# Cross-attention and a routed MoE on one core: routing done per batch during attention, notes scattered to expert places in DRAM, two lead tiles of expert 0 begun early, the first layer norm's scaling on ScalarE

## The chip, the cores and the metric

The kernel runs on 1 core of one Trainium2 chip. The metric is the device time in microseconds (us); lower is better. In the text PE is TensorE, and ScalarE, VectorE, GpSimd and SyncE are the ACT, DVE, POOL and SP of the rows.

## What is computed

Four batches of 512 rows with 512 columns, all float32:

```python
x = x + xattn(layernorm(x), ctx, mask)           # softmax(q @ ctx.T / sqrt(512)) @ ctx, ctx 512 x 512 a batch
h = layernorm(x).reshape(2048, 512)
logits = h @ router_weight.T                     # 8 experts
top_vals, top_idx = top_k(logits, 2)
gates = softmax(top_vals)                        # the two add up to 1
y = sum over experts e of gate_e * ((silu(a) * b) @ w_out[e].T)   # a, b = halves of h @ w_in[e].T, 1024 each
x = x + y + bias
```

## The kernel before

**Attention.** There are 16 row tiles of 128 rows, four a batch. Tile n = 4b + j has a slot. In slot n PE transposes the normalised rows of tile n+1 (`rows_turn`), makes the scores of tile n, transposes the probabilities of n-1 (`probs_turn`) and makes the readout of n-2 (`read`). Every product of 32-bit values is three matmuls, as each operand is split into a high part (a copy on ScalarE) and a low part (a subtract on VectorE or GpSimd). VectorE normalises the rows of n+2 (L925), takes the row maxima, the low parts and the residual with its statistics; ScalarE makes exponentials, square roots and high parts. The square root of a batch's variances comes once a batch, in the slot j = 2 (`root_in`, `root`, `root_out`), and ScalarE loads a table whenever it goes from exponential to square root or back. In slot j = 3 of batch b the rows of batch b-1, normalised a second time by ScalarE (`normalise2`, L720), are transposed, copied (`rows2_copy`, L727) and multiplied with the router (`logits`, L541). SyncE stores them to `xn_rows` in DRAM. GpSimd makes low parts of the context (`ctx_lo`, L352), adds the bias to `resid` (L360) and stores it to `out` as a base. Batches 1 and 2 are one loop body.

**Routing.** When all logits are there, VectorE makes the two largest of every row, ranks (with PE), slots, one-hot tables, and from them with 32 matmuls (L606) each slot's token and gate, then the plan of the tiles. A tile is 128 slots of one expert; the plan's rows tell each engine its expert, whether it differs from the last (changed), whether another is to be loaded and whether the tile is live. `keep_clock` are PE matmuls whose output nobody reads.

**Expert loop.** A tile gathers its 128 rows (L412), transposes them (`x_turn`), and per quarter c of the hidden width does `up(t, c)` (12 matmuls, L626), `silu` (L826), `product` (L1176), `g_turn`, `g_hi`, `g_lo` (L1180), `down(t, c)` (6 matmuls, L644). The loop body starts with `up(t, 1)` and ends with `up(t+1, 0)` and `down(t, 3)`. `y_out` (L1188) scales by the gate, and GpSimd adds the result to `out` by an indirect DMA (L458). Where the expert changes, new weights are split: `win_hi`, `wout_hi` on ScalarE (L756), `win_lo` on VectorE (L1162), `wout_lo` on GpSimd (L396).

Each engine runs its own instructions in the order written; the order is written out by hand, and semaphores join the engines.

## Time and profile before

| | |
|---|---|
| median of 3 runs | 859.76 us (859.4 to 862.01) |
| profiled execution, span | 860.2 us |
| PE busy | 802.8 us, 93% |
| VectorE busy | 396.0 us, 46% |
| ScalarE busy | 318.6 us, 37% |
| GpSimd busy | 323.7 us, 38% |
| PE's granted clock, mean over the span | 0.968 of full |

The profiled execution's own time is its span of 860.2 us. Busy time is the time in which an instruction of the engine ran. A granted clock of 1.00 is 2.4 GHz, 0.50 is 1.2 GHz.

### The profile page before, as it was taken

What the parts mean: (1) busy time and instruction counts of PE and PEld (TensorE: products, weight loads), DVE (VectorE), ACT (ScalarE), POOL (GpSimd) and SP (SyncE); (2) the same over time, 40 slices, a digit from 0 to 9 for tenths busy, and PEclk for the clock granted to TensorE, in tenths of its full rate; (3) what the DMA queues carried; (4) which work ended last, traced back from release to release, by engine and by line L of the source; (5) the groups of instructions that cost most, each with busy time, mean ns of one, the idle gap of its engine ahead of it and who ended that gap; (6) DMA issues with size and microseconds to landing.
All of it is one profiled execution on the core that took longest, in us unless ns stands there. A gap on an engine that the chain in (4) does not pass through costs nothing.

```text
span 860.2 us, 17726 instructions
## 1 busy us (share of the span) xinstructions
PE 802.8 (93%) x3892; PEld 659.5 (77%) x3893; DVE 396.0 (46%) x826; ACT 318.6 (37%) x780; POOL 323.7 (38%) x371
## 2 busy tenths in 40 slices
PE   5899999349999999999999999999999999999993
PEld 5778788248888888888888888888888888888882
DVE  4786774995222723263452272222362227226321
ACT  3555647203222622262352262222352226226321
POOL 4335253724112551246272254112173126414621
PEclk9999999759999999999999999999999999999997
DMA  8523453403611281119145128111136122811211
GB/s 279 182 90 131 156 214 123 171 0 106 250 24 24 72 286 32 24 24 329 24 178 176 26 85 279 24 24 28 33 134 219 24 32 92 267 24 24 36 25 24
DMA packets 28512, 92.48 MB, mean 108 GB/s; under 512 B 3344, under 2 KB 3344, under 8 KB 24400
## 3 DMA queue, kind: packets, MB, share of 16 engines
...
q8 instruction: 6, 0.10, 0.0%
q14 instruction: 10, 0.08, 0.0%
...
## 4 chain that ended last, share of the span: by engine, by line
PE 85%; DVE 6%; issue 2%; POOL 1%; ACT 0%; DVEq 0%; ACTq 0%; POOLq 0%
PE bank L626 46%; PE bank L644 23%; PE bank L484 7%; PE bank L526 4%; PE bank L509 3%; PE bank L541 1%; DVE work L1070 1%; POOL wout L422 1%; DVE bn L890 0%; DVE resid L964 0%; PE bank L606 0%; DVE bn L968 0%; DVE probs L1152 0%; DVE rows L925 0%; DVE wout L1113 0%
## 5 line engine op out<-in xcount | busy, mean ns | idle before, releaser
L626 PE MATMUL bank<-win,rowsT 128*128 128x512 f32 x1740 | 430.4, 397 | 0.9 <-DVE rowsT L1170 0.9
L626 PEld LDWEIGHTS bank<-win,rowsT 128*128 128x128 f32 x1740 | 318.5, 188 | 64.2 <-DVE rowsT L1170 1.1
L644 PE MATMUL bank<-wout,gT 128*128 128x512 f32 x864 | 222.4, 399 | 0.0
L1176 DVE TENSOR_TENSOR work<-bank,work 128x256 f32<-128x256 f32 x145 | 61.3, 423 | 282.4 <-ACT work L826 277.3
L644 PEld LDWEIGHTS bank<-wout,gT 128*128 128x128 f32 x864 | 154.1, 188 | 33.1 <-DVE gT L1180 6.0
L826 ACT ACTIVATE work<-bank 128x256 f32<-128x256 f32 x145 | 56.0, 386 | 321.1 <-PE bank L626 321.1
L407 POOL COPY sink_pool<-ones 128x1 f32<-128x1 f32 x119 | 21.9, 188 | 284.7 <-ACT sink_act L811 280.8
L396 POOL TENSOR_TENSOR wout<-raw_out,wout 128x1024 fp32r<-128x1024 f32 x30 | 94.0, 3150 | 33.3 <-ACT wout L756 28.4
L1180 DVE TENSOR_TENSOR gT<-bank,gT 128x256 fp32r<-128x256 f32 x144 | 60.0, 417 | 60.4 <-ACT gT L831 60.4
L1162 DVE TENSOR_TENSOR win<-raw_in,win 128x2048 fp32r<-128x2048 f32 x28 | 72.7, 2596 | 22.7 <-ACT win L756 22.7
L831 ACT ACTIVATE gT<-bank 128x256 fp32r<-128x256 f32 x144 | 54.9, 381 | 71.5 <-PE bank L484 71.5
L458 POOL DMA_INDIRECT out<-probs,idx_to x36 | 57.4, 1595 | 55.1 <-DVE probs L1188 48.8
L352 POOL TENSOR_TENSOR win<-raw_in,win 128x512 f32 (+1 forms) x30 | 39.3, 1336 | 62.6 <-ACT win L685 62.5
L756 ACT ACTIVATE win<-raw_in 128x2048 fp32r<-128x2048 f32 x32 | 61.3, 1916 | 3.0 <-issue 3.0
L484 PE MATMUL bank<-ident,work 128*128 128x128 f32 x288 | 54.7, 271 | 0.0
L484 PEld LDWEIGHTS bank<-ident,work 128*128 128x128 f32 x288 | 40.0, 139 | 18.8
L412 POOL DMA_INDIRECT rows<-xn_rows,idx x38 | 38.3, 1009 | 33.1 <-POOL idx L447 30.8
L526 PE MATMUL bank<-win,wout 128*128 128x512 f32 (+1 forms) x192 | 49.7, 409 | 0.1
L811 ACT COPY sink_act<-ones 128x1 f32<-128x1 f32 x239 | 38.8, 190 | 26.3 <-issue 23.6
L509 PE MATMUL bank<-win,rowsT 128*128 128x512 f32 (+1 forms) x192 | 47.6, 397 | 0.0
L484 PE MATMUL bank<-ident,rows 128*128 128x128 f32 x220 | 33.9, 277 | 9.7 <-DVE rows L925 4.6
L509 PEld LDWEIGHTS bank<-win,rowsT 128*128 128x128 f32 x192 | 36.9, 192 | 7.8
...
## 6 DMA issues: line engine op xcount, KB each, us to landing
raw_in<-w_in SPq DMA_DIRECT2D x152, 1024.0 KB
raw_out<-w_out SPq DMA_DIRECT2D x152, 512.0 KB
...
```

The costliest lines, as they stand in the source:

```text
L396: return pool.tensor_tensor(wout[:, LO, c, :], raw_out[:, c, :], wout[:, HI, c, :], ALU.subtract)
L458: pool.indirect_dma_start(out, bass.IndirectOffsetOnAxis(idx_to[:], 0), probs[:, 0, :], None, compute_op=ALU.add).then_inc(y_added, 16)
L484: mm = pe.transpose(dst[:, k * P:(k + 1) * P], src[:, k * P:(k + 1) * P], ident[:])
L509: mm = pe.matmul(b_scores[j % 2][:], rowsT[j % 2][:, s, k, :], ctx_part(par, 0, v, k), start=False, stop=(m == 3 * KD))
L526: mm = pe.matmul(b_read[:], probsT[j % 2][:, s, k, :], ctx_part(par, 1, v, k), start=(m == 0), stop=(m == 3 * KM - 1))
L626: mm = pe.matmul(b_h[c][:], rowsT[0][:, s, k, :], win[:, v, c, k * CF:(k + 1) * CF], start=(m == 0), stop=(m == 3 * KD - 1))
L644: mm = pe.matmul(b_y[:], gT[c % 2][:, s, k, :], wout[:, v, c, k * D:(k + 1) * D], start=(c == 0 and m == 0), stop=(c == CHUNKS - 1 and m = ...
L756: return act.activation(dst[:, HI, c, :], raw[:, c, :], ACT.Copy)
L826: act.activation(silus[c % 2], b_h[c][:, 0:CG], ACT.Silu).then_inc(silu_done, 1)
L1162: dve.tensor_tensor(win[:, LO, c, :], raw_in[:, c, :], win[:, HI, c, :], ALU.subtract).then_inc(win_ready[c], 1)
L1176: dve.tensor_tensor(gated[c % 2], b_h[c][:, CG:CF], silus[c % 2], ALU.mult).then_inc(g_done, 1)
L1180: dve.tensor_tensor(gT[c % 2][:, LO, :, :].rearrange("p k q -> p (k q)"), b_gT[c % 2][:, 0:CG], gT[c % 2][:, HI, :, :].rearrange("p k q -> ...
```

## The change

- LN1's scaling (`normalise`) moves from VectorE to ScalarE, between `probs_hi` and `exps` of a slot.
- The router's work is done per batch: for batches 0 and 1 in slots j = 0, 1 of batches 2 and 3, for batch 2 and 3 among the first lead tile's work. The large one-hot tables and the 32 matmuls go.
- Each row's notes (token, gate, target; 12 bytes for each of its two experts) are scattered by GpSimd, 8 indirect DMAs a batch, to a place in DRAM that belongs to its expert. SyncE loads all notes back in one DMA before the loop. The plan tells each tile its place.
- Two tiles of expert 0 (lead) take their rows from batches 0 and 1. They start before attention's last read; the first is written out by hand between the router's last steps.
- The base in `out` is stored by SyncE without the bias; `y_out` adds the bias and then scales by the gate (the gates add up to 1).
- Batches are written out one after the other, with no loop. Where the expert doesn't change, the splits are skipped. `keep_clock` stays only at the start.

The diff, cut to its core (indented less; one removed line stands for GpSimd's bias and base):

```diff
+def store_base(b):
+    sp.wait_ge(resid_done, TB * b + TB + 2)
+    sp.dma_start(out_tiles[:, TB * b:TB * b + TB, :], resid[:, TB * b:TB * b + TB, :]).then_inc(out_based[b], 16)
+def store_rows(b):
+    for i in range(2):
+        sp.wait_ge(rows2_ready, TB * b + 2 * i + 2)
+        sp.dma_start(xn_tiles[:, TB * b + 2 * i:TB * b + 2 * i + 2, :], rows2[b][:, 2 * i:2 * i + 2, :]).then_inc(xn_stored[b], 16)
...
+        sp.wait_ge(rows2T_done, TB + 2)
+        for c in range(CHUNKS):
+            load_wout(c, 0)
+    if b:
+        store_base(b - 1)
+        store_rows(b - 1)
+sp.wait_ge(scattered[0], 16 * TOP_K * TB)
+sp.wait_ge(scattered[1], 16 * TOP_K * TB)
+sp.dma_start(lead_notes[:], notes_all[:, 0:LEAD, :]).then_inc(lead_in, 16)
+store_base(B - 1)
+sp.wait_ge(out_based[B - 2], 16)
+sp.wait_ge(rows2_ready, TB * (B - 1))
+sp.dma_start(bias_bc, bias.to_broadcast((P, D))).then_inc(bias_in, 16)
+store_rows(B - 1)
+for c in range(CHUNKS):
+    sp.wait_ge(win_ready[c], 1)
+    sp.wait_ge(wout_ready[c], 1)
+    load_win(c, 1)
+    load_wout(c, 1)
+sp.wait_ge(scattered[2], 16 * TOP_K * TB)
...
-def base_out(b):
...
+def scatter(b):
+    pool.wait_ge(routed, b + 1)
+    pool.wait_ge(blank_in, 16)
+    for j in range(TB):
+        for c in range(TOP_K):
+            pool.indirect_dma_start(notes_dram, bass.IndirectOffsetOnAxis(places_i[:, b, c, j:j + 1], 0),
+                                    to_note[:, TB * b + j, c, :], None).then_inc(scattered[b], 16)
...
+for b in range(B):
+    for j in range(TB):
+        for piece in ctx_pieces(b, j):
+            ctx_lo(*piece)
+        if j == 2 and b >= 2:
+            scatter(b - 2)
...
+def next_rows(t):
+    pool.wait_ge(gathered, 16 * t)
+    pool.sem_inc(order, 1)
+    pool.tensor_copy(idx, notes[:, bass.ds(place_at_tile(pool, t), 1), TOKEN]).then_inc(idx_ready, 1)
+    pool.wait_ge(idx_ready, t - 1)
+    pool.sem_inc(order, 1)
+    gather(t, xn_dram)
+def gather_lead(t):
+    pool.wait_ge(xT_done, t)
+    pool.indirect_dma_start(xrow, None, xn_dram[0:2 * TB * P, :],
+                            bass.IndirectOffsetOnAxis(lead_notes[:, t, TOKEN:TOKEN + 1], 0)).then_inc(gathered, 16)
+pool.wait_ge(lead_in, 16)
+for b in range(2):
+    pool.wait_ge(xn_stored[b], 32)
+pool.wait_ge(rowsT_done, TT + 1)
+gather_lead(0)
+pool.wait_ge(scores_done, TT + 2)
+pool.wait_ge(win_hi[1], 1)
+win_lo_of(1).then_inc(win_ready[1], 1)
+pool.wait_ge(wout_hi[0], 1)
+wout_lo_of(0).then_inc(wout_ready[0], 1)
+pool.wait_ge(gathered, 16)
+gather_lead(1)
+scatter(2)
+pool.wait_ge(wout_hi[1], 1)
+wout_lo_of(1).then_inc(wout_ready[1], 1)
+scatter(3)
...
+def add_y(t, lead=False):
+    pool.wait_ge(y_added, 16 * t + 16)
+    target = lead_notes[:, t, TARGET:TARGET + 1] if lead else notes[:, bass.ds(place_at_tile(pool, t), 1), TARGET]
+    pool.tensor_copy(idx_to, target).then_inc(idx_to_ready, 1)
+    pool.wait_ge(idx_to_ready, t + 1)
+    pool.sem_inc(order, 1)
+    pool.wait_ge(y_scaled, t + 1)
+    pool.sem_inc(order, 1)
+    pool.indirect_dma_start(out, bass.IndirectOffsetOnAxis(idx_to, 0), probs[:, 1, :], None,
+                            compute_op=ALU.add).then_inc(y_added, 16)
...
+pool.wait_ge(plan_ready, 1)
+pool.wait_ge(notes_in, 16)
+for b in range(2, B):
+    pool.wait_ge(xn_stored[b], 32)
+next_rows(2)
+for b in range(B):
+    pool.wait_ge(out_based[b], 16)
+add_y(0, lead=True)
+next_rows(3)
+splits(1)
...
+def rank(b):
+    pe.wait_ge(counted, b + 1)
+    to = b_route(b)[:, RANK_AT:RANK_AT + E * TB]
+    pe.matmul(to, not_earlier[:], both_et.rearrange("p e t -> p (e t)"), start=True, stop=False)
+    pe.matmul(to, ones[:], upto[:, b % 2, :, :].rearrange("p e t -> p (e t)"), start=False, stop=True)
+    pe.matmul(b_route(b)[:, TOTAL_AT:TOTAL_AT + E], ones[:], upto[:, b % 2, :, TB - 1], start=True, stop=True).then_inc(ranked, 1)
...
+    if b >= 2 and j == 1:
+        rank(b - 2)
...
+probs_turn(TT - 1)
+read(TT - 2)
+x_turn(0)
+read(TT - 1)
+rows2_turn(B - 1, 0)
+rows2_turn(B - 1, 1)
+up(0, 0, 0)
+rank(B - 2)
+logits(B - 1, 0)
+logits(B - 1, 1)
+up(0, 1, 0)
+rows2_turn(B - 1, 2)
+rows2_turn(B - 1, 3)
+g_turn(0, 0)
+up(0, 2, 0)
+logits(B - 1, 2)
+logits(B - 1, 3)
+g_turn(0, 1)
+pe.wait_ge(rank_taken, B - 1)
+down(0, 0, 0)
+up(0, 3, 0)
+rank(B - 1)
+g_turn(0, 2)
+down(0, 1, 0)
+x_turn(1)
+down(0, 2, 0)
+g_turn(0, 3)
+up(1, 0, 0)
+down(0, 3, 0)
+pe.wait_ge(plan_ready, 1)
+tile(1, 0, expert_at_tile(pe, 2))
+with pe.Fori(LEAD, LEAD + SLOT_TILES) as t:
+    live = flag_at_tile(pe, LIVE, t)
+    with pe.If(live != 0):
+        tile(t, expert_at_tile(pe, t), expert_at_tile(pe, t + 1))
...
+def normalise(n):
+    b, j = n // TB, n % TB
+    act.wait_ge(rstd_ready, 2 * b + 2)
+    act.wait_ge(rowsT_done, n + 1)
+    act.activation(rows[:, n % 2, :], at(resid, n), ACT.Identity, bias=shift[:, TB + j:TB + j + 1],
+                   scale=rstd[:, TB + j:TB + j + 1]).then_inc(rows_ready, 1)
...
+    if n + 2 < TT:
+        normalise(n + 2)
+    exps(n, j)
+    if b >= 2 and j == 1:
+        gate_exps(b - 2)
...
+for n in range(TT):
+    slot(n // TB, n % TB)
+    if n == TT - 2:
+        first_win_hi(0)
+        first_win_hi(1)
+first_win_hi(2)
+first_win_hi(3)
+act.wait_ge(scores_done, TT + 2)
+for c in (2, 3):
...
+probs_hi(TT - 1)
+act.wait_ge(scores_done, TT + 2)
+x_hi(0)
+gate_exps(B - 2)
+root(B + 1, EARLY)
+normalise2(B - 1, 0)
+normalise2(B - 1, 1)
+act.wait_ge(read_done, TT + 2)
+first_wout_hi(0)
+rows2_copy(B - 1, 0)
+rows2_copy(B - 1, 1)
+root(B + 2, LATE)
+normalise2(B - 1, 2)
+normalise2(B - 1, 3)
+silu(0, 0)
+first_wout_hi(1)
+silu(0, 1)
+g_hi(0, 0)
+rows2_copy(B - 1, 2)
+rows2_copy(B - 1, 3)
+silu(0, 2)
+g_hi(0, 1)
+gate_exps(B - 1)
+silu(0, 3)
+g_hi(0, 2)
+act.wait_ge(h_ready, 4)
+x_hi(1)
+g_hi(0, 3)
...
+def route_first(b):
+    dve.wait_ge(logits_done, TB * b + TB + 2)
+    step(dve.tensor_copy(lg_et, b_route(b)[:, 0:TB * E].rearrange("p (t e) -> p e t", e=E)))
+    pick(lg_et, top_et[:, 0, :, :], first1, max1)
+    step(dve.scalar_tensor_tensor(out=masked_et, in0=top_et[:, 0, :, :], scalar=LOWEST, in1=lg_et,
+                                  op0=ALU.mult, op1=ALU.add))
+def route_second(b):
+    pick(masked_et, top_et[:, 1, :, :], first2, max2)
+    dve.tensor_tensor(gate_in, max2, max1, ALU.subtract).then_inc(gate_asked, 1)
...
+def route_count(b):
+    up_now = upto[:, b % 2, :, :]
+    step(dve.tensor_tensor(both_et, top_et[:, 0, :, :], top_et[:, 1, :, :], ALU.add))
+    scan = dve.tensor_tensor_scan(up_now.rearrange("p e t -> p (e t)"), not_first[:].rearrange("p e t -> p (e t)"),
+                                  both_et.rearrange("p e t -> p (e t)"), 0.0, ALU.mult, ALU.add)
+    if b == 0:
+        scan.then_inc(counted, 1)
+    else:
+        step(scan)
+        dve.tensor_tensor(up_now, up_now, per_expert(upto[:, (b - 1) % 2, :, TB - 1]), ALU.add).then_inc(counted, 1)
+def route_gates(b):
+    dve.wait_ge(gate_given, b + 1)
+    step(dve.tensor_scalar(gate_sum, gate_ex, 1.0, None, ALU.add))
+    step(dve.reciprocal(to_note_f[:, TB * b:TB * b + TB, 0, GATE], gate_sum))
+    step(dve.tensor_tensor(to_note_f[:, TB * b:TB * b + TB, 1, GATE], to_note_f[:, TB * b:TB * b + TB, 0, GATE], gate_ex, ALU.mult))
+def route_slots(b):
+    dve.wait_ge(ranked, b + 1)
+    if b == 1 or b == B - 1:
+        step(dve.tensor_copy(totals[:], b_route(b)[:, TOTAL_AT:TOTAL_AT + E]))
+    ranks = b_route(b)[:, RANK_AT:RANK_AT + E * TB].rearrange("p (e t) -> p e t", e=E)
+    dve.tensor_tensor(slot_et, ranks, per_expert((expert_at if b < 2 else expert_at2)[:]), ALU.add).then_inc(rank_taken, 1)
+    dve.wait_ge(rank_taken, b + 1)
+    step(dve.tensor_tensor(picked[:], top_et, slot_et.unsqueeze(1).to_broadcast((P, TOP_K, E, TB)), ALU.mult))
+    step(dve.tensor_reduce(slots[:], picked[:].rearrange("p c e t -> p c t e"), AX, ALU.add))
+    step(dve.tensor_copy(slots_i[:], slots[:]))
+    step(dve.tensor_scalar(halves_i[:], slots_i[:], 7, None, ALU.arith_shift_right))
+    step(dve.tensor_copy(halves[:], halves_i[:]))
+    step(dve.tensor_scalar(slots[:], slots[:], float(PLACES), None, ALU.mult))
+    dve.scalar_tensor_tensor(out=places_i[:, b, :, :], in0=halves[:], scalar=1.0 - P * PLACES, in1=slots[:],
+                             op0=ALU.mult, op1=ALU.add).then_inc(routed, 1)
+def lead_plan():
+    step(dve.tensor_scalar(lead_rows, totals[:, 0:1], float(LEAD * P), None, ALU.min))
+    step(dve.tensor_scalar(lead_count[:], is_first[:], lead_rows, None, ALU.mult))
+    step(dve.scalar_tensor_tensor(out=expert_at2[:], in0=is_first[:], scalar=float(LEAD * P), in1=expert_at[:],
+                                  op0=ALU.mult, op1=ALU.add))
+    step(dve.tensor_tensor(expert_at2[:], expert_at2[:], lead_count[:], ALU.subtract))
...
+    if b >= 2:
+        if j == 0:
+            route_first(b - 2)
+            route_second(b - 2)
+            route_count(b - 2)
+        if j == 1:
+            route_gates(b - 2)
+            route_slots(b - 2)
+        if j == 2 and b == 3:
+            lead_plan()
...
+def y_out(t, lead=False):
+    dve.wait_ge(y_part, 4 * t + CHUNKS + 2)
+    dve.sem_inc(order, 1)
+    dve.tensor_tensor(probs[:, 0, :], b_y[:], bias_bc, ALU.add).then_inc(y_copied, 1)
+    dve.wait_ge(y_added, 16 * t + 16)
+    dve.sem_inc(order, 1)
+    dve.wait_ge(y_copied, t + 2)
+    dve.sem_inc(order, 1)
+    gate = lead_notes_f[:, t, GATE:GATE + 1] if lead else notes_f[:, bass.ds(place_at_tile(dve, t), 1), GATE]
+    dve.tensor_scalar(probs[:, 1, :], probs[:, 0, :], gate, None, ALU.mult).then_inc(y_scaled, 1)
...
+first_win_lo(0)
+route_first(B - 2)
+probs_lo(TT - 1)
+route_second(B - 2)
+dve.wait_ge(mv2_done, TT - 2)
+root_in(B + 1, EARLY)
+x_lo(0)
+root_out(B + 1, EARLY)
+residual(TT - 2)
+route_count(B - 2)
+residual(TT - 1)
+dve.wait_ge(mv2_done, TT)
+root_in(B + 2, LATE)
+route_gates(B - 2)
+root_out(B + 2, LATE)
+first_win_lo(2)
+route_slots(B - 2)
+product(0, 0)
+product(0, 1)
+g_lo(0, 0)
+first_win_lo(3)
+product(0, 2)
+route_first(B - 1)
+g_lo(0, 1)
+route_second(B - 1)
+route_count(B - 1)
+product(0, 3)
+route_gates(B - 1)
+route_slots(B - 1)
+g_lo(0, 2)
+first_wout_lo(2)
+x_lo(1)
+g_lo(0, 3)
+first_wout_lo(3)
+plan_runs()
+product(1, 0)
+dve.wait_ge(bias_in, 16)
+dve.wait_ge(lead_in, 16)
+y_out(0, lead=True)
+plan_tiles()
+plan_out()
+dve.wait_ge(plan_ready, 1)
+dve.wait_ge(notes_in, 16)
+tile(1, lead=True)
+with dve.Fori(LEAD, LEAD + SLOT_TILES) as t:
+    live = flag_at_tile(dve, LIVE, t)
+    with dve.If(live != 0):
+        tile(t)
```

## Rows read from the trace of the kernel before

**Rows 1.** Stretches: span, busy (instructions) by engine, granted clock, DMA share, GB/s.
```profile
84.60:96.70 12.10, 11.09 (x55) 8.83 (x53) 10.61 (x28) 6.17 (x10) 4.85 (x4) 1.00 0.50 173
129.50:141.70 12.20, 11.95 (x80) 10.53 (x79) 5.19 (x12) 7.88 (x14) 5.84 (x5) 1.00 0.41 153
158.30:201.60 43.30, 15.60 (x80) 14.99 (x81) 39.02 (x63) 7.34 (x13) 22.99 (x12) 0.57 0.23 79
204.40:847.10 642.70, 642.60 (x3025) 522.89 (x3024) 243.42 (x507) 221.83 (x616) 230.20 (x290) 1.00 0.33 98
```
**Rows 2.** Chain of waits at both ends of the expert loop: start, us, what.
```profile
201.60 5.74 PE bank L626 x24
...
842.89 2.75 PE bank L626 x12
845.64 1.37 PE bank L644 x6
```
**Rows 3.** Timeline: small VectorE operations of the routing (start, us, instruction).
```profile
161.01 0.37 DVE L1072 TENSOR_REDUCE rows<-work 128x16 f32<-128x128 f32 x1
...
177.36 0.18 DVE L1104 CAST slots_i<-slots 128x32 int32<-128x32 f32 x1
```
**Rows 4.** Timeline, slots 10 and 11: the normalise of tile 12, and PE's wait.
```profile
96.06 0.55 DVE L925 TENSOR_SCALAR rows<-resid,mvs,rstd 128x512 f32 x1 [0.24 <-DVE shift L917]
...
96.73 0.65 PE L484 MATMUL bank<-ident,rows 128*128 128x128 f32 x4 [1.05 <-DVE rows L925]
```
**Rows 5.** Timeline of ScalarE, slots 14 and 15 and behind.
```profile
124.16 1.28 ACT L681 ACT_TABLE_LOAD   x1
...
125.45 0.21 ACT L681 ACTIVATE ve<-ve 128x4 f32<-128x4 f32 x1
...
133.12 1.08 ACT L727 ACTIVATE raw_out<-bank 128x512 f32<-128x512 f32 x2 [2.04 <-PE bank L484]
...
140.01 1.91 ACT L756 ACTIVATE win<-raw_in 128x2048 fp32r<-128x2048 f32 x1
```
**Rows 6.** Timeline behind attention: GpSimd's subtracts and VectorE beside them.
```profile
162.26 8.95 POOL L392 TENSOR_TENSOR win<-raw_in,win 128x2048 fp32r<-128x2048 f32 x2
162.46 8.91 DVE L1070 TENSOR_TENSOR work<-work,rows 128x128 f32<-128x128 f32 x1
```
**Rows 7.** Timeline of PE: the last logits of slot 15.
```profile
139.69 1.95 PE L541 MATMUL bank<-router,raw_out 128*128 128x8 f32 x16 [0.25 <-ACT raw_out L727]
```
**Rows 8.** Stretches of PE alone: span, busy, granted clock, DMA share, GB/s.
```profile
142.80:146.00 3.20, 3.20 (x9) 0.50 0.00 0
...
193.00:197.90 4.90, 4.90 (x26) 0.56 0.18 53
```
**Rows 9.** The page's groups: busy us, mean ns of one, idle time before.
```profile
L1180 DVE TENSOR_TENSOR gT<-bank,gT 128x256 fp32r<-128x256 f32 x144 | 60.0, 417 | 60.4 <-ACT gT L831 60.4
L1162 DVE TENSOR_TENSOR win<-raw_in,win 128x2048 fp32r<-128x2048 f32 x28 | 72.7, 2596 | 22.7 <-ACT win L756 22.7
```
**Rows 10.** Timeline at the plan's end: GpSimd's subtract, VectorE's last step, ScalarE's first.
```profile
196.12 2.36 POOL L396 TENSOR_TENSOR wout<-raw_out,wout 128x1024 fp32r<-128x1024 f32 x1
...
199.03 0.14 DVE L1155 CAST in_use<-rows 1x1 int32<-1x1 f32 x1
...
200.13 0.19 ACT L811 COPY sink_act<-ones 128x1 f32<-128x1 f32 x1 [2.74 <-DVE in_use L1155]
```
**Rows 11.** Timeline: the last result's scaling.
```profile
847.34 0.75 DVE L1188 TENSOR_SCALAR probs<-bank,gate_of 128x512 f32<-128x512 f32 x1 [0.74 <-PE bank L644]
```
**Rows 12.** By tile: GpSimd's indirect DMAs, ns min/median/max, and us to landing.
```profile
L412 POOL DMA_INDIRECT rows<-xn_rows,idx x38: 982/1006/1070, 195.0 to 837.9; - x38
DMA to landing us min/median/max: 3.2/3.4/7.1
...
L458 POOL DMA_INDIRECT out<-probs,idx_to x36: 1576/1595/1622, 224.5 to 848.9; - x36
DMA to landing us min/median/max: 4.6/4.9/10.6
```

966 lines of the change are left out of this document (399 added, 567 removed).

## The prediction

> **What bounds the kernel now.** I read the stretches table first, then the two ends of the expert loop in the chain of waits, then the timelines of the engines between. The span falls into three parts. In the expert loop, from 204.4 to 847.1, PE is busy 642.6 of 642.7 us [rows 1]: nothing beside it matters there. In attention PE is nearly full, but VectorE is not far behind: 10.6 of 12.1 us in the stretch from 84.6 [rows 1]. Between them, from 158.3 to 201.6, PE is busy 15.6 of 43.3 us, at the lower clock for most of it, and VectorE 39.0 [rows 1]: this is the routing of all 16 tiles at once. The gap is what the change can win; the loop is what stays.
>
> A tile is bound by PE alone. up(0,0) and up(0,1) are 24 matmuls from 201.60 in 5.74 us, so up(0,1), where the loop body begins, starts at 204.5; the last down ends at 847.0 [rows 2]. 36 tiles: 642.5 / 36 = 17.85 us each. An up is 2.75 us and a down 1.37 [rows 2]; what is left, 17.85 - 11.0 - 5.5 = 1.35, is 12 transposes at 0.11.
>
> **Number of tiles.** The reference's own inputs give the experts 557, 582, 342, 411, 801, 614, 495 and 294 rows: 36 tiles. In batches 0 and 1 expert 0 has 277, over the 256 that two lead tiles hold, so both are full, its rest is 301 rows in 3 tiles, and the sum stays 2 + 34 = 36. The loop after costs what it does now per tile: VectorE gets one more 0.75 us instruction (the bias) where it is under half busy. So all depends on when up(1,1), the first matmul behind the plan, starts, against 204.5 + 17.85 = 222.3, the time at which the kernel before has as many tiles left.
>
> **Batch 2: routing of batch 0 in attention.** A small VectorE instruction costs 0.18 us at 32 elements and 0.37 for a reduction of 128 [rows 3]; each waits for the one before, so with the gap I take 0.23 a step (0.20 to 0.27). Slot 8 gains route_first, route_second and route_count, 15 steps, 3.4 us; slot 9 gains route_gates and route_slots, 11 steps, 2.5. VectorE has no room for them: in the stretch from 84.6 to 96.7, from that slot's statistics to the normalise of row tile 12, it is idle 1.5 us [rows 1], and PE stands waiting 1.05 us for that normalise at its end [rows 4]. So 5.9 us go on PE's path nearly whole. The normalise that leaves VectorE gives back 0.55, but comes back on ScalarE with 0.76, behind the same root. On ScalarE the exponential's table load, 1.28 us [rows 5], was done while it waited for VectorE; now normalise(12) stands ahead of it and waits for the root, so the load comes after it. That, and what is queued behind it (exps, normalise2, the copies that the router's matmuls wait for), I put at 1.4. Batch 2: 5.9 + 0.2 + 1.4 = 7.5 us later. Below: 0, if the steps fill VectorE's idle time in other slots. Above: 10, if GpSimd's ctx_lo blocks them too.
>
> That block is real here: a VectorE operation of 128x128 with both inputs in SBUF took 8.91 us, exactly while GpSimd ran two subtracts [rows 6]. The biases that GpSimd added to resid go, so in attention I count it at nothing, and in the tail below with 2.2 us once.
>
> **Batch 3.** It has no statistics of a next batch, so the steps fit better; I take 1.8 us. But ScalarE now does first_win_hi(0) and (1), 1.91 us each, ahead of slot 15, and rows2_copy, which came at 133.12 as soon as its transposes were there [rows 5], comes behind them; PE's logits(2,0) wait. Of 3.8 us some 3.8 show, as PE has only one transpose group left to do. Batch 3: 5.6 (0 to 7). Slot 15, which ended at 141.6 [rows 7], now ends at 154.7.
>
> **The tail, from slot 15's end to up(1,1).** Each stretch below goes by the queue that ends last.
> (a) To the residual of tile 14, which frees the bank of the last read: ScalarE has four more splits (2 x 1.91 for win, 2 x 1.0 for wout, half the size) in front of probs_hi(15); then probs_lo, route_second's 6 steps, the gates' exponential, a table load of 1.28 and root, root_out, x_lo, residual. ScalarE begins them 1.5 us before the slot's end, 5.9 + 0.6 - 1.5 = 5.0; the rest is 0.7 + 1.4 + 1.7 + 1.2 + 1.2 = 6.2, and 0.4 for GpSimd's win_lo(1): 11.6 us. x_turn(0) and the gather lie beside it.
> (b) PE from there: read(15) after 8 us of idling. PE, hardly used in the gap before, worked from 193.0 to 197.9 at a mean clock of 0.56 [rows 8], so read(15) is 4.4 us instead of 2.8. Then up(0,0) to up(0,2), 8.3; four logits groups, 3.9; rank 0.7; 20 transposes 2.2. Together 19.5. After such small matmuls before, the clock stood at 1.2 GHz for 3.2 us with PE busy [rows 8]; I add 2.5 for one or two of those.
> (c) VectorE from the last logits: route_first 1.6, g_lo 0.4 [rows 9], route_second 1.4, GpSimd's wout_lo(1) in its way 2.2 of 2.36 [rows 10]; on ScalarE the table of silu is loaded again behind the exponential, 1.3 + 0.6; product 0.4, gates and slots 2.6, g_lo 0.4, wout_lo(2) 1.1; PE's down(0,2) and transposes 1.6; g_hi, g_lo 0.8, wout_lo(3) 1.1; plan_runs 1.9, product 0.4, y_out 1.6, plan_tiles 2.2, plan_out 1.7 (21 steps: 17 small at 0.23 or a little less, four of 300 to 350 elements, estimated at 0.5 from the two sizes in [rows 3]). Sum 23.3.
> (d) From plan_ready to an instruction that uses a register loaded from the plan: in_use ends at 199.17 and ScalarE starts at 200.13 [rows 10], 1.0. PE has stood for 6 us: 2.0 for its clock.
> Sum: 154.7 + 11.6 + 19.5 + 2.5 + 23.3 + 3.0 = 214.6, against 222.3: 7.7 us won. win_lo (2.6 us [rows 9], less when alone) is hidden behind PE in (b); if PE were quick it would cost 1 to 2.
>
> On table loads the row says that the activation follows the load at once: load at 124.16 for 1.28, activation at 125.45 [rows 5]. The Trainium skill, "ScalarE: Activation LUTs", section What ACT_TABLE_LOAD costs, says that each switch of set costs a drain beside the load, 2.66 us together. By it the three switches on the path would make the time 4 us more. The trace disagrees, and its 1.28 stands in the sum.
>
> **The end.** After the last down now one VectorE instruction of 0.75 us stands before the add [rows 11]. It becomes two, with a register load between them: +1.0 (0.6 to 1.7).
> So the execution is 860.2 - 7.7 + 1.0 = 853.5. The median of the runs is 859.76, 0.4 under this execution's span: **853 us**. The unknown parts (tail +-5, attention -13 to +4) give this case 846 to 859.
>
> **Notes through DRAM, unseen in the trace.** Eight scatters a batch on GpSimd. A gather of the same form holds GpSimd 1.0 us, and lands 3.4 after its start; an add holds it 1.6 and takes 4.9 [rows 12]. I take 1.0, the gather's, as both only move. Below: 0.5. Above: 2.5, an estimate half again over the add, as each write is 12 bytes and goes to DRAM. At 1.0, scatter(1) ends 9 us ahead of slot 15's end; its landing, the load of the lead notes (about 2) and the gather take as long, and PE comes to x_turn(0) 3 us later. scatter(3) can start with route_slots(3), 13 us before plan_ready, and ends 5 before it; landing, the load of the notes, idx and the gather of tile 2 make 3.4 + 2.1 + 2.0 + 3.4 = 11, and x_turn(2) is 7.3 to 9.3 us behind up(1,1), 8.3 to 10.3 behind plan_ready: 2 to 4 us to spare.
>
> **Rivals.**
> Routing hides in attention. If the 5.9 us and the steps of batch 3 go into idle time of later slots, and only the splits show, the 13 us become 2 to 4: 853 - 10 = 843. For it: in slot 15 VectorE is busy only 5.2 of 12.2 us [rows 1]. Against: the steps don't stand there but ahead of the chain in [rows 4], which has no slack and has PE waiting at its end.
> The notes end last (slower). With s per scatter, scatter(2) stands before wout_lo(1), which down(0,1) waits for, and scatter(3) before the gather of tile 2. At s = 1.6 the loss is about 1.5; at 2.5, scatter(2) makes down(0,1) and all behind it 8 to 9 us late, and tile 2's rows are 5 late beyond: 853 + 13 = 866. From about 1.9 on it takes the whole gain. For it: the add's 1.6, and rows of 12 bytes. Against: the gather's 1.0. The Trainium skill, "DMA: Bandwidth & Descriptors" (section Specifications), puts 512 bytes as the least for full rate, with a read-modify-write below; by it the scatters land later, in this rival's direction. No row of before shows such a write.
> PE's clock (slower). If PE stays at 1.2 GHz through (b) and the first downs, the 15 us that I counted at full clock double less the 2.5 allowed: 853 + 12 = 865. For it: PE stops at every step of the tail, and even a busy stretch fell once [rows 8]. Against: that one was back after 3.2 us.
>
> **Chances.** My forecast 0.57, hiding 0.16, notes 0.13, clock 0.10, anything else 0.04. What a measurement of this kernel can tell from no change is 0.3%, 2.6 us: 857.2 to 862.3. Of the forecast's 0.57 some 0.08 lie above 857. Faster: 0.49 + 0.16 + 0.02 = 0.67; same 0.08 + 0.05 = 0.13; slower 0.20. Range: 841 to 867.
>
> **What would show it.** PE's transposes of row tile 12, now at 96.73 [rows 4], at 102 to 103, and the last logits of slot 15, now at 139.69 [rows 7], at 152 to 153: right for attention; under 4 us late, the first rival. The first matmul behind plan_ready between 210 and 218. GpSimd's scatters at 1.0 each; at 2 or more the second rival. Granted clock under 0.8 over the tail would be the third. The loop's tiles still 17.85 apart: if they are not, the prediction is wrong in a part that I took as fixed.

## The result and the profile after

The kernel after takes 907.28 us (median; 905.21 to 908.09) against 860.49 for the kernel before (the three runs above and one more): a ratio of 1.0531, 95% interval 1.0507 to 1.0554. It is slower by 5.3%, and it lies far outside the range of 841 to 867. The profiled execution has a span of 905.8 us.

The first view to read is the stretches: the two spans of attention that [rows 1] show of before, then the tail, then the loop from up(1,1) to the last down. Columns as in [rows 1].

```profile
84.60:96.70 12.10, 11.48 (x59) 9.11 (x57) 11.10 (x39) 5.68 (x11) 2.55 (x2) 1.00 0.46 173
129.50:141.70 12.20, 11.35 (x62) 9.45 (x61) 10.83 (x40) 9.28 (x14) 5.18 (x6) 1.00 0.80 294
...
160.00:210.45 50.45, 37.41 (x168) 30.55 (x169) 33.42 (x103) 16.87 (x28) 24.01 (x19) 0.77 0.50 178
210.45:888.40 677.95, 646.02 (x2940) 515.37 (x2940) 246.38 (x411) 191.08 (x371) 211.50 (x171) 0.98 0.30 84
```

up(1,1) starts at 210.45, where the kernel before had as many tiles left at 222.3. So at that point the kernel after is ahead by 11.9 us. Then 35 tiles take 677.9 us where they took 624.7, and PE, which was busy 642.6 of 642.7 us in the loop [rows 1], is now idle for 31.9 us of it. So the loop costs 53.2 us more; 4.2 more are lost behind it (the last down ends at 888.4 of 905.8, before at 847.0 of 860.2), and the rest of the kernel wins 11.9.

The second view is the distance from one tile's transposes of x to the next, read from PE's timeline. Before, all are 17.81 to 17.89. After, a tile whose expert stays takes 17.97, and the seven tiles in which the expert changes take 23.8 to 24.4, with 18.0 to 18.9 for the tile behind each. A change costs about 6.7 us, seven of them 47, and 0.13 on each of the 34 distances 4.4: 51.4 of the 53.2 us. The other 1.8 are the first matmuls behind up(1,1)'s start, at a lower clock (4.57 us for 2.75).

The third view is PE's waits inside the loop (engine line waited for: us in total, times, longest). Before it has no row at all. After:

```profile
PE bank L495 <- DVE work L1165: 28.4, 7, 4.1
PE bank L634 <- DVE gT L1169: 3.5, 7, 0.5
```

L1165 is the product of up's halves, which VectorE makes for PE's transposes. Where does it come late? The timeline of one change tells. First VectorE and PE of the kernel before (start us, us, instruction), where L1176 is the product, L1188 the scaling of the tile's result and L1162 win_lo:

```profile
292.07 2.29 DVE L1162 TENSOR_TENSOR win<-raw_in,win 128x2048 fp32r<-128x2048 f32 x1 [1.38 <-ACT win L756]
294.28 0.42 DVE L1176 TENSOR_TENSOR work<-bank,work 128x256 f32<-128x256 f32 x1
294.62 0.74 DVE L1188 TENSOR_SCALAR probs<-bank,gate_of 128x512 f32<-128x512 f32 x1
295.27 3.52 DVE L1162 TENSOR_TENSOR win<-raw_in,win 128x2048 fp32r<-128x2048 f32 x1
298.72 0.41 DVE L1176 TENSOR_TENSOR work<-bank,work 128x256 f32<-128x256 f32 x1
...
299.45 0.38 PE L484 MATMUL bank<-ident,work 128*128 128x128 f32 x2
...
292.07:299.13 7.06, 7.06 (x34) 5.83 (x33) 7.06 (x6) 5.62 (x8) 6.06 (x2) 1.00 0.11 22
```

The last row is the stretch table for these seven microseconds: VectorE is busy 7.06 of 7.06. The product ends at 299.13 and PE takes it at 299.45. VectorE, 0.38 busy over the loop, has 0.3 us of slack at the one place that counts. Now the kernel after at its change (L1137 win_lo, L1175 and L1181 the two operations of y_out, L1165 the product, L402 GpSimd's wout_lo):

```profile
284.19 10.44 POOL L402 TENSOR_TENSOR wout<-raw_out,wout 128x1024 fp32r<-128x1024 f32 x3 [8.03 <-ACT wout L759]
...
285.42 0.42 DVE L1165 TENSOR_TENSOR work<-bank,work 128x256 f32<-128x256 f32 x1
286.23 3.69 DVE L1137 TENSOR_TENSOR win<-raw_in,win 128x2048 fp32r<-128x2048 f32 x1 [0.40 <-ACT win L759]
289.84 0.68 DVE L1175 TENSOR_TENSOR probs<-bank,resid 128x512 f32<-128x512 f32 x1
291.51 0.91 DVE L1181 TENSOR_SCALAR probs<-probs,notes_sb 128x512 f32<-128x512 f32 x1 [0.99 <-DVE probs L1175]
294.21 0.42 DVE L1165 TENSOR_TENSOR work<-bank,work 128x256 f32<-128x256 f32 x1 [1.79 <-issue]
...
294.69 0.44 PE L495 MATMUL bank<-ident,work 128*128 128x128 f32 x2 [4.04 <-DVE work L1165]
295.02 2.32 PE L634 MATMUL bank<-wout,gT 128*128 128x512 f32 x6
```

Product to product was 4.4 us and is 8.8: win_lo 3.69, the bias 0.68, 0.99 of standing before the gate (the place of the gate in the notes is loaded into a register there), the gate 0.91, and then 1.79 of issue (the loop's own branches and three register loads) with nothing beside it. The register loads are in the trace of VectorE's sequencer (engine operation count: ns least/median/most, start us; L232 loads the gate's place, L235 flags, L229 an expert):

```profile
L232 DVEq TENSOR_LOAD <-plan x1: 312/312/312, 290.8 to 290.8; - x1
L235 DVEq TENSOR_LOAD <-plan x2: 297/302/308, 291.9 to 293.4; - x2
L229 DVEq TENSOR_LOAD <-plan x1: 308/308/308, 292.7 to 292.7; - x1
```

With the register operations beside them they follow each other at 0.7 to 0.8 us. In the kernel before, y_out's 0.74 came first and the long win_lo last, and the loop's two loads there, at 295.80 and 296.59, lie within win_lo's 3.52 us. PE waits 4.04, and its clock falls behind the wait, as it does at all seven changes:

```profile
285.42:294.63 9.21, 5.24 (x24) 3.93 (x22) 6.03 (x7) 3.48 (x6) 9.21 (x4) 1.00 0.58 187
294.69:301.40 6.71, 6.71 (x25) 5.35 (x26) 1.03 (x3) 1.44 (x2) 4.17 (x4) 0.75 0.97 366
```

At a mean clock of 0.75 over 6.71 us of busy PE, 1.7 us are lost. 4.1 + 1.7 + 0.5 (the wait for gT) is 6.3 of the 6.7.

### The profile page after: what moved, and what is told of

It reads as the page before. It is cut to its first block, busy times and chain, and to the rows that moved or that the text cites. A ratio compares the mean times of both kernels' runs of the same rounds, so it can differ in the third digit from the quotient of the medians.

```text
span 905.8 us, 16520 instructions
## 1 busy us (share of the span) xinstructions
PE 822.4 (91%) x3824; PEld 662.3 (73%) x3825; DVE 383.0 (42%) x805; ACT 304.3 (34%) x561; POOL 303.6 (34%) x270
## 4 chain that ended last, share of the span: by engine, by line
PE 69%; DVE 10%; issue 9%; ACT 6%; DVEq 2%; ACTq 1%; DMA 1%; POOL 0%; SPq 0%; POOLq 0%
PE bank L616 34%; PE bank L634 20%; PE bank L495 6%; PE bank L535 4%; ACT win L759 3%; PE bank L518 3%; DVE win L1137 2%; PE bank L554 1%; DMA raw_in<-ctx_cols 1%; DVEq L235 1%; DVE work L1165 1%; DVE probs L1175 1%; DVE gT L1169 1%; DVEq L232 1%; DVE resid L987 1%
## 5 line engine op out<-in xcount | busy, mean ns | idle before, releaser
L616 PE MATMUL bank<-win,rowsT 128*128 128x512 f32 x1740 | 440.1, 403 | 6.3 <-DVE in_use L1099 6.3
L634 PE MATMUL bank<-wout,gT 128*128 128x512 f32 x864 | 233.8, 413 | 6.2 <-DVE gT L1169 3.5
L634 PEld LDWEIGHTS bank<-wout,gT 128*128 128x128 f32 x864 | 159.2, 194 | 43.7 <-DVE gT L1169 11.0
L1165 DVE TENSOR_TENSOR work<-bank,work 128x256 f32<-128x256 f32 x145 | 61.2, 422 | 299.5 <-ACT work L843 228.9
L453 POOL DMA_INDIRECT out<-probs,both_idx x36 | 57.8, 1605 | 258.8 <-DVE probs L1181 251.3
L402 POOL TENSOR_TENSOR wout<-raw_out,wout 128x1024 fp32r<-128x1024 f32 x30 | 94.5, 3170 | 68.0 <-ACT wout L759 67.9
L1137 DVE TENSOR_TENSOR win<-raw_in,win 128x2048 fp32r<-128x2048 f32 x31 | 83.2, 2685 | 24.9 <-ACT win L759 24.9
L495 PE MATMUL bank<-ident,work 128*128 128x128 f32 x288 | 56.4, 278 | 28.4 <-DVE work L1165 28.4
L407 POOL DMA_INDIRECT rows<-xn_rows,both_idx x36 | 44.6, 1238 | 53.0 <-PE bank L495 41.5
L356 POOL TENSOR_TENSOR win<-raw_in,win 128x512 fp32r<-128x512 f32 x30 | 39.4, 1335 | 68.1 <-ACT win L701 68.1
L535 PE MATMUL bank<-win,wout 128*128 128x512 f32 x192 | 53.7, 434 | 7.3 <-DVE resid L987 7.3
L518 PE MATMUL bank<-win,rowsT 128*128 128x512 f32 x192 | 51.0, 419 | 0.0
L535 PEld LDWEIGHTS bank<-win,wout 128*128 128x128 f32 x192 | 38.6, 208 | 15.6 <-issue 7.5
L495 PE MATMUL bank<-ident,rows 128*128 128x128 f32 x212 | 35.6, 295 | 8.2 <-ACT rows L717 8.2
L364 POOL DMA_INDIRECT notes<-to_note,places_i x32 | 33.9, 1059 | 26.1 <-DVE places_i L1058 17.4
```

Of the source, the lines that this page charges most:

```text
L402: return pool.tensor_tensor(wout[:, LO, c, :], raw_out[:, c, :], wout[:, HI, c, :], ALU.subtract)
L453: pool.indirect_dma_start(out, bass.IndirectOffsetOnAxis(idx_to, 0), probs[:, 1, :], None, compute_op=ALU.add).then_inc(y_added, 16)
L495: mm = pe.transpose(dst[:, k * P:(k + 1) * P], src[:, k * P:(k + 1) * P], ident[:])
L518: mm = pe.matmul(b_scores[j % 2][:], rowsT[j % 2][:, s, k, :], ctx_part(b % 2, 0, v, k), start=False, stop=(m == 3 * KD))
L535: mm = pe.matmul(b_read[:], probsT[j % 2][:, s, k, :], ctx_part(b % 2, 1, v, k), start=(m == 0), stop=(m == 3 * KM - 1))
L616: mm = pe.matmul(b_h[c][:], rowsT[0][:, s, k, :], win[:, v, c, k * CF:(k + 1) * CF], start=(m == 0), stop=(m == 3 * KD - 1))
```

## The experiments

Twelve kernels. Unless said otherwise an edit is made on the kernel after. Ratios are to runs of the kernel before taken beside the experiment (medians 861.28 to 862.16 us). "Change" is the distance of x's transposes in a tile in which the expert changes, "stay" that in another.

**e1_yfirst: the order at the end of the loop's body.**

```diff
                 product(t + 1, 0)
-                win_lo(3, next_e, next_changed)
                 y_out(t, lead)
+                win_lo(3, next_e, next_changed)
```

> Only the order at the end of a tile on VectorE changes: y_out(t) before win_lo(3), as in the kernel before. Theory (end-of-tile order: at an expert change win_lo(3) stands ahead of y_out's two operations, and product(t+1,1) comes behind both, 4.0 us late for PE, which then also loses its clock): the 4.1 us waits at the seven changes fall to about 2, as y_out's own chain of 2.9 us is still there but win_lo's 2.3 to 3.7 us hides the loop's control behind it; some 3 to 4 us a change come back: 880 to 887. Rival (the second operation and its waits alone are too long, the order does not matter): 900 or more. Rival (the new weights arrive late): unchanged, 907.

Measured: 883.36 us, 1.0238 of before (1.0197 to 1.0278). Five changes take 21.3, two 22.2 and 22.5, stay 17.97. PE's wait for the product is 15.4 us, where it was 28.4. The order was nearly half of the loss: the 34 distances are 21.0 us shorter, of 47 that the changes cost. Behind a wait of 2.2 us PE's clock fell at only two of the seven changes, and these are the two longer ones. One of each kind (stretches of PE alone):

```profile
291.21:298.10 6.89, 6.89 (x34) 1.00 0.98 381
645.96:652.90 6.94, 6.94 (x28) 0.77 1.02 365
```

**e2_yone: y_out in one operation.** y\*gate + bias/2 (two results per token, so half of the bias each), and the gate's register load moved ahead of the waits.

```diff
+                gate = ... notes_f[:, bass.ds(place_at_tile(dve, t), 1), GATE]
                 dve.wait_ge(y_part, 4 * t + CHUNKS + 2)
-                dve.tensor_tensor(probs[:, 0, :], b_y[:], bias_bc, ALU.add).then_inc(y_copied, 1)
                 dve.wait_ge(y_added, 16 * t + 16)
-                dve.wait_ge(y_copied, t + 2)
-                gate = ... notes_f[:, bass.ds(place_at_tile(dve, t), 1), GATE]
-                dve.tensor_scalar(probs[:, 1, :], probs[:, 0, :], gate, None, ALU.mult).then_inc(y_scaled, 1)
+                dve.scalar_tensor_tensor(out=probs[:, 1, :], in0=b_y[:], scalar=gate, in1=bias_bc,
+                                         op0=ALU.mult, op1=ALU.add).then_inc(y_copied, 1)
```

> y_out is one operation, (y times gate) plus half the bias, with its register load ahead of the waits; order as in the changed kernel, win_lo(3) first. The two experts of a row each add half the bias, so the sum is the same. Theory (order): about 2 us of the 4.1 us wait go at each change (0.48 of the operation, 0.99 between the two, part of the register load), with the clock 3 us: 885 to 893. Rival (the second operation is all of it): the waits are gone, 860 to 865. Rival (weights late): 907. The tail of the program is 0.7 us shorter in any case.

Measured: 869.22 us, 1.0091 (1.0059 to 1.0122). Change 19.45 and 18.17 behind it, stay 17.97; waits 2.3 for the product (0.4 at most) and still 3.5 for gT. The single operation with its load ahead of the waits, and win_lo still ahead of it, takes away 36 of the 47 us (the 34 distances are 35.6 us shorter). This run doesn't part the two. My theory of 885 to 893 missed: the order is not a cost of its own, it counts only while the chain is longer than the slack.

**e3_yboth: both.**

> Both edits together: y_out first, and one operation. Theory: VectorE's end of tile is that of the kernel before, the waits at the seven changes are gone, tiles at a change take 18 us like the others: 47 us less than the changed kernel, 858 to 863. If the waits stay over 1 us each, something else at a change (the splits on ScalarE, the load of weights, the branches) makes them, and the time is over 870.

Measured: 868.55 us, 1.007 (1.0047 to 1.0093): no gain over e2 that this can tell. Change 18.77, but 18.83 behind it, with 1.0 us of PE's issue at up(1) seven times. I had expected 858 to 863 and missed: with the chain short again, something else ends last.

**e4_peloads: PE's register loads.** After has three where before had one (e, next_e, live); two more are added, whose values aren't used.

```diff
                 with pe.If(live != 0):
+                    expert_at_tile(pe, t)
+                    expert_at_tile(pe, t + 1)
                     tile(t, expert_at_tile(pe, t), expert_at_tile(pe, t + 1))
```

> The changed kernel with two register loads more at the start of every iteration on PE (nobody uses them). Theory (PE's register loads at the loop's start show, 0.13 us a tile for two more than before): the period of a tile without a change goes from 17.97 to 18.1 to 18.3, the time up by 4 to 11 us. Rival (the 0.13 us have another cause, such as the skipped branches of the other engines): 17.97 stays.

Measured: 938.55 us, 1.0886 (1.0833 to 1.0939). Stay 19.26: 1.29 more, 0.65 for each load, far above the expectation. The waits say what it is: in a tile that stays no other engine is late, PE's own sequencer is.

```profile
PE bank L616 <- issue: 29.6, 26, 1.3
```

So the step from one load to three in the change took up what slack there was (0.13 a tile), and each further one costs in full.

**e5_peload, e6_otherloads, e7_loads: register loads moved into the middle.** All on e2. e5 loads PE's next_e behind g_turn(t,0); e6 loads ScalarE's values ahead of silu(t,1), and VectorE's behind product(t,1), both of which have slack before the next work; e7 has both.

```diff
-                    tile(t, expert_at_tile(pe, t), expert_at_tile(pe, t + 1))
+                    tile(t, expert_at_tile(pe, t))
...
                 g_turn(t, 0)
+                next_e = expert_at_tile(pe, t + 1)
                 up(t, 2, e)
...
+                next_changed = flag_at_tile(act, CHANGED, t + 1)
+                next_e = expert_at_tile(act, t + 1)
                 silu(t, 1)
                 g_hi(t, 0)
-                next_changed = flag_at_tile(act, CHANGED, t + 1)
-                next_e = expert_at_tile(act, t + 1)
...
-                next_e = expert_at_tile(dve, t + 1)
-                next_changed = flag_at_tile(dve, CHANGED, t + 1)
                 product(t, 1)
+                next_e = expert_at_tile(dve, t + 1)
+                next_changed = flag_at_tile(dve, CHANGED, t + 1)
                 g_lo(t, 0)
```

> On top of the one-operation y_out: PE reads the next tile's expert behind g_turn(t,0), in the middle of the tile, and not at the loop's start. Theory (the 0.13 us more of every tile are the third register load at the loop's start, of which two more cost 1.29 us when added): the period of unchanged tiles falls from 17.97 to 17.84 to 17.86 us, 4 us in all, 865. Rival (the place does not matter, a load costs its 0.65 us wherever it stands): 17.97 or, as it stands between matmuls, up to 18.6; 869 to 890.

Measured: 863.5 us, 1.0017 (1.0001 to 1.0033). Stay 17.84, as before the change; change 19.42.

> On top of the one-operation y_out: ScalarE reads its two registers of a tile ahead of silu(t,1), where it waits for PE anyway, and VectorE behind product(t,1). Theory (at a change the split of the weights starts 0.8 us late against PE since ScalarE reads two registers and not one in front of it, and VectorE's loads stand in front of product(t,1)): the change's remaining excess of 1.7 us falls under 1, both 0.5 and 0.3 us waits of PE go: 863 to 865. Unchanged tiles stay at 17.97. Rival (the excess comes from the branches or GpSimd's subtracts blocking VectorE): 869.

Measured: 865.25 us, 1.0036 (1.0021 to 1.0051). Stay 17.97, change 18.67 and 18.15 behind it.

> Both edits of the two kernels above together. Theory: the gains add, 859 to 861, which is the kernel before again and shows that all of the loop's loss was the end of the tile and the register loads. If it stays over 865, the loop holds a further loss.

Measured: 858.91 us, 0.9965 (0.9948 to 0.9981). Stay 17.84, change 18.67, 17.85 behind it. PE's only wait in the loop is

```profile
PE bank L495 <- DVE work L1166: 3.1, 7, 0.5
```

The two are separate costs: PE's load is paid in every tile, the others' at the changes. With them gone 0.82 us a change is left, of which 0.44 is this wait.

**e12_before_two_ops: one part alone, on the kernel before.** Nothing of the change but a second operation at the end of y_out, no register load between the two, and win_lo(3) still last.

```diff
 dve.tensor_scalar(probs[:, 0, :], b_y[:], col(gate_of, t), None, ALU.mult).then_inc(y_copied, 1)
+dve.wait_ge(y_copied, t + 2)
+dve.tensor_scalar(probs[:, 1, :], probs[:, 0, :], 1.0, None, ALU.mult).then_inc(y_scaled, 1)
```

> The kernel before with only one thing changed: y_out is two operations, the gate's, and then a copy by 1.0 into the other half of the buffer, from which the add goes. No register load between them, win_lo(3) still last. Theory A (a second dependent operation at the loop's end is itself the cost of an expert change): changes grow by 0.7 to 1.2 us each, plus 0.6 at the end: 865 to 869. Theory B (what costs is what the kernel after has beside it: the order with win_lo(3) ahead, and register reads that nothing hides): changes within 0.2 us of now, 860.3 to 862.5.

Measured: 884.66 us, 1.0251 (1.0217 to 1.0286). Theory A's direction, but near five times its size: changes 20.4 to 21.6 and up to 19.1 behind them, 3.9 us for a change. The timeline of a change (L1189 and L1191 the two operations, L1163 win_lo, L1177 the product, L397 GpSimd's wout_lo):

```profile
290.95 10.50 POOL L397 TENSOR_TENSOR wout<-raw_out,wout 128x1024 fp32r<-128x1024 f32 x3 [4.05 <-ACT wout L757]
...
292.49 0.74 DVE L1189 TENSOR_SCALAR probs<-bank,gate_of 128x512 f32<-128x512 f32 x1
293.27 1.53 DVE L1191 TENSOR_SCALAR probs<-probs 128x512 f32<-128x512 f32 x1
294.73 4.48 DVE L1163 TENSOR_TENSOR win<-raw_in,win 128x2048 fp32r<-128x2048 f32 x1
299.13 0.41 DVE L1177 TENSOR_TENSOR work<-bank,work 128x256 f32<-128x256 f32 x1
...
299.60 0.44 PE L485 MATMUL bank<-ident,work 128*128 128x128 f32 x2 [2.10 <-DVE work L1177]
...
314.88 0.43 DVE L1191 TENSOR_SCALAR probs<-probs 128x512 f32<-128x512 f32 x1
```

At 314.88, where no expert changes, the same operation takes 0.43 us. Beside GpSimd's subtracts it takes 1.53, and win_lo 4.48 where it was 3.52. All three have their inputs in SBUF; the first operation, which reads a PSUM bank, is 0.74 in both kernels. So the operation adds 0.4 + 1.1 + 1.0 = 2.5 us at the change. Less the slack of 0.3 it is PE's wait of 2.1, and the clock, which fell behind six of the seven waits, makes it 3.9. The operation takes 1.53 at all seven changes and 0.43 in the 29 other tiles. This is the block of [rows 6], at a place where the prediction didn't look for it. No run took GpSimd's subtracts away: that they are the cause rests on their lying beside it at each change and at no other tile.

The Trainium skill, "SBUF — State Buffer", section SBUF: two separate sides, has a rule for this: VectorE and GpSimd share a pair of SBUF ports as an exclusive lock, which VectorE takes for an operation with two inputs in SBUF (against a GpSimd operation that reads SBUF) or in a mode that uses both ports, and the one that comes second stands for the whole of the other's instruction. The trace agrees in kind: 1.53 against 0.43 beside GpSimd's subtracts, 0.74 both times for the operation that reads PSUM. The second operation has one input in SBUF; in which mode it ran, no row shows.

**e8_winlate: the two splits of win behind slot 15**, on e2.

```diff
-                if n == TT - 2:
-                    first_win_hi(0)
-                    first_win_hi(1)
+            first_win_hi(0)
+            first_win_hi(1)
             first_win_hi(2)
```

> On top of the one-operation y_out: ScalarE's first_win_hi(0) and (1) come behind slot 15, as in the kernel before, and not ahead of it. Theory of the prediction (they hold up rows2_copy and by it PE's router matmuls by 2.7 us, and the clock falls there): the last logits of slot 15 come 2.7 to 4.5 us earlier; the splits now stand in front of probs_hi(15), so that of it 0 to 2 us reach the end: 866 to 869. Rival (they are better where they are, as everything behind slot 15 waits for ScalarE): 871 to 873.

Measured: 865.1 us, 1.0036 (1.002 to 1.0051), 4.1 us under e2, and a little under the 866 to 869 of the expectation. up(1,1) starts at 203.64. Counted from slot 0's scores, slot 15's scores come 117.6 us later, where e2 has 118.2 and the kernel after 119.3, and up(1,1) 69.9 us behind those instead of 73.6 in e2. The second, 3.7 us, is what the splits took in front of rows2_copy. The first is not theirs, as they stand only in slot 14. Over these kernels it goes with PE's clock, which from 66 to 78 us was 0.72 in the kernel after, 0.86 in e2 and here, and 1.00 in e9 (117.0 us); of the 0.6 us against e2 the cause is open.

**e9_all: e7 and e8 together.**

> The kernel after with everything that helped so far: one-operation y_out with its register load ahead of the waits, PE's next expert number read in the middle of the tile, ScalarE's and VectorE's numbers read ahead of work that waits anyway, and the first two splits of win behind slot 15. Theory (loop and tail are separate costs, so the gains add): 858.9 less the 4.1 us that the late splits gave = 854 to 856, PE's first up(1,1) near 203.5, unchanged tiles 17.84, changes 18.7. Rival (the early start was paid back, for example because VectorE's plan ends nearer to the notes' landing and tile 2 comes late): 857 to 859.

Measured: 855.37 us, 0.9928 (0.9901 to 0.9954); span 853.4, up(1,1) at 204.03, stay 17.83, change 18.66. The gains add. This version beats both kernels, the kernel before by 0.7%.

```profile
283.41 0.74 DVE L1178 SCALAR_TENSOR_TENSOR probs<-bank,notes_sb,resid 128x512 f32<-128x512 f32 x1
284.07 0.41 DVE L1165 TENSOR_TENSOR work<-bank,work 128x256 f32<-128x256 f32 x1
```

This is its VectorE at the end of a change, with the order of the kernel after: the product follows y_out with no idle time, where the kernel after had 1.79 us of issue.

**e10_ln_on_vector: LN1's scaling back on VectorE**, on e9.

```diff
-                act.activation(rows[:, n % 2, :], at(resid, n), ACT.Identity, bias=shift[...], scale=rstd[...])
+                dve.tensor_scalar(rows[:, n % 2, :], at(resid, n), mvs[:, TB + j, 0:1], rstd[...], ALU.subtract, ALU.mult)
```

> As e9_all, with the scaling of LN1 back on VectorE (subtract mean, multiply, one operation behind root_out), as in the kernel before. Attention's batches 0 and 1 were 2 to 3.6 us quicker after the change, which the prediction had not. Theory A (that gain is the scaling's move off VectorE): slot 7 starts 2 to 4 us later than in e9_all, slot 11 too, less about 1 us that ScalarE's table order gives back; 856 to 858 in all. Theory B (the gain is GpSimd's bias additions that went, and with them VectorE's blocking): slot 7 starts within 0.7 us of e9_all, and the batch 2 delay shrinks by 1 to 1.6 us, so 853 to 855.

Measured: 854.62 us, 0.991 (0.988 to 0.9941), which can't be told from e9. From slot 0's scores to slot 7's: before 45.8 us, after 42.4, e9 42.4, here 43.1. The kernel of e12, whose attention is that of the kernel before, takes 44.7. So attention won 2.3 to 3.4 us early, and 0.8 of it are the scaling's. The rest went with the rest of the change; GpSimd's bias additions are what I think of, but no run took them alone. From slot 0 to slot 11 it is 82.7 us here and 80.6 in e9. But this isn't shown to be the scaling's: 1.6 of the 2.1 us lie between slots 8 and 9, where PE's clock was 0.79 here and 1.00 in e9, and e8, with the scaling on ScalarE and a clock of 0.81 there, has 81.8. This execution also started slot 0 earlier by 1.5 us, so that up(1,1) comes at 204.79, 0.8 behind e9's. Theory A's 2 to 4 us at slot 7 are out. Theory B is right for slot 7 only if 0.8 counts as its 0.7, and of the gain that it expected in batch 2 nothing shows.

**e11_route0_later: batch 0's routing behind root_out**, on e9.

```diff
+                if b == 2 and j == 2:          # VectorE, behind root_out
+                    route_first(0); route_second(0); route_count(0)
+                if b == 2 and j == 3:
+                    rank(0)                    # PE, at the head of slot 11
```

> As e9_all, with batch 0's routing steps moved in batch 2 from slots 8 and 9 to behind root_out in slot 10 and into slot 11 (first, second, count in slot 10; slots, then gates, in slot 11; PE's rank and GpSimd's scatter(0) move with them). Theory A (the steps cost because they stand ahead of the statistics' chain, root_in to the normalise of row tile 12): row tile 12 comes 3 to 5 us earlier, slot 12 too, 850 to 852 in all. Theory B (VectorE has no room anywhere in batch 2, so the same 26 steps cost the same wherever they stand): slot 13 starts within 1 us of e9_all, 854 to 857.

Measured: 862.52 us, 1.0007 (0.9991 to 1.0023), 7 us slower than e9: both theories missed. The statistics' chain did come early, as A has it: the last operation of root_out starts at 90.74, where it is 96.91 in e9. But PE's rank now stands at the head of slot 11 and waits for the end of the same steps:

```profile
95.86 2.48 POOL L356 TENSOR_TENSOR win<-raw_in,win 128x512 fp32r<-128x512 f32 x2 [6.69 <-ACT win L706]
...
96.03 1.13 DVE L1016 TENSOR_TENSOR tables<-tables,small 128x32 f32<-128x32 f32 x1
97.20 1.19 DVE L1017 TENSOR_TENSOR tables<-tables,falling 128x32 f32<-128x32 f32 x1
...
99.19 0.23 DVE L1035 TENSOR_TENSOR_SCAN upto<-not_first,tables 128x32 f32<-128x32 f32 x1
...
99.47 0.63 PE L563 MATMUL bank<-tables,not_earlier 128*128 128x32 f32 x2 [7.06 <-DVE upto L1035]
```

7.06 us of waiting where e9 waits 4.13 for the scaled rows. Two of the steps take 1.13 and 1.19 instead of 0.19, and they lie just inside GpSimd's two subtracts from 95.86 to 98.34, as in e12. So the chain of waits moved from the normalise to the rank. These 3 us are under half of the 7: another 3.6 are lost between the scores of slots 11 and 15, where PE's rank of batch 1 waits 1.61 and the clock is lower (0.89 for 0.94 from 112 to 142 us); that part was not followed further. That the steps could hide with the rank placed later was not tried, and stays open.

## Why the prediction was wrong

**The step that failed** is one sentence: "The loop after costs what it does now per tile: VectorE gets one more 0.75 us instruction (the bias) where it is under half busy." Under half busy is the mean over 642.7 us [rows 1]. At a change y_out is two operations of 0.68 and 0.91 us, with 0.99 and 1.79 us of standing around them, and the tiles cost 51.4 us more. The last sign that the prediction set for being wrong, tiles that are not 17.85 apart, is the one that came. Four things put the operation on the path:
- At a change VectorE is busy 7.06 of 7.06 us, and its slack is 0.3 us. Any operation there is on PE's path. e12 has a second operation alone: 23.4 us by the medians.
- The second operation reads SBUF, and beside GpSimd it takes 1.53 for 0.43 and lengthens win_lo by 1.0. The prediction read this from [rows 6], and used it for the tail and attention, but not for the loop, in which GpSimd subtracts for 10 us on end at each change.
- The register load between the operations, and the loads and branches at the loop's head, which win_lo no longer hides: e1 (the order), e2 (a single operation with the load ahead of it) and the sequencer's rows.
- The clock behind each wait of 4 us: 0.75 over 6.7 us, seen in the trace and in no run by itself. The prediction allowed for it in the tail only.
The register loads of PE come on top with 0.13 a tile (e5), those of ScalarE and VectorE together with 0.8 a change (e6). For the loop the prediction counted the instructions that compute, and none of the loads, though the diff shows two more for PE in every tile. The change's order, win_lo ahead of y_out, isn't mentioned in it at all.

**Attention.** Batch 2 was put at 7.5 us and measures 6.6: slot 8 starts 1.9 us earlier than before, slot 12 4.7 later. The transposes of row tile 12 were expected at 102 to 103; they are at 100.21, with a wait of 4.13 us for the normalise on ScalarE. The reasoning held. What the sum lacked are the 2 to 3.6 us by which slots 7 and 8 come earlier. Batch 3 was put at 5.6 us and measures 6.7 from slot 12's scores to the last logits. The last logits of slot 15 start at 151.06, expected 152 to 153. The first rival, that the steps hide, is out: PE stands for them.

**The splits ahead of rows2_copy** were priced at 3.8 us; taking them away gave 3.7 behind slot 15's scores (e8). The prediction named a cost of the change here that could be avoided.

**The tail.** The sum's up(1,1) starts at 212.6, and does its work as if from 214.6 with the clock's 2.0. It starts at 210.45, and its 12 matmuls take 4.57 us where they take 2.75 at full clock, so as if from 212.3: 2.3 us better than the sum. Of these, 1.7 had come before the tail: slot 15's last logits end at 153.0, put at 154.7. read(15) stands 7.29 us for the residual, put at 8, and then takes 5.46, put at 4.4; at the clock of 0.56 that the prediction names, its 2.8 us would have been 5.0. The third rival is out for the tail by its time and not by its sign: the clock over the tail is 0.77, under the 0.8 that the prediction set, but the 12 us did not come, and the time was under the sum. The same mechanism then came back in the loop: seven times 1.7 us.

**The notes.** 32 scatters at 1.06 us, taken at 1.0 (L364 is the scatter; mean 1059 ns). Between two there are 0.3 us of issue, which the sum hadn't:

```profile
L364 POOL DMA_INDIRECT notes<-to_note,places_i x32 | 33.9, 1059 | 26.1 <-DVE places_i L1058 17.4 <-issue 8.7
```

The second rival is out. The transposes of tile 2's rows come at 219.46, 9.0 us behind up(1,1), within the 7.3 to 9.3 that was worked out.

**The table loads.** ScalarE's timeline of the kernel after, in slot 7:

```profile
58.73 1.28 ACT L728 ACT_TABLE_LOAD   x1
60.03 0.69 ACT L728 ACTIVATE probs<-bank,smax 128x512 f32<-128x512 f32 x1
```

The load takes 1.28 us, as [rows 5] have it, and the activation follows 0.02 us behind it. The row kept in the sum was the right one: the trace disagrees with the 4 us by the Trainium skill's "ScalarE: Activation LUTs", section What ACT_TABLE_LOAD costs.

**The end.** Put at +1.0: from the last down's end to the add's start it is 3.2 us for 1.9, so +1.2. From the add's start to the end of the span it is 14.3 for 11.3, in e7 and e9 too, but 11.3 in e12, which has the kernel before around it. These 3 us belong to the changed kernel, and nothing was predicted for them. GpSimd's queue shows where they lie: its closing drain starts 6.3 us behind the add's start where it was 4.7, as it first goes through five passes of the loop whose tile is not live, at 1.2 us or more each, where the kernel before had three; and the drain takes 7.75 us for 6.32 (7.75 in e9, 6.32 in e12). Why it is longer is open.

```profile
L51 POOLq DRAIN  x1: 7747/7747/7747, 897.8 to 897.8; - x1
```

Together: 853.5, less 2.3 (up to up(1,1)), plus 51.4 (34 distances in the loop), plus 3.2 (the end, 4.2 for 1.0) is 905.8, the span.
